# A fourth of x moved from turned to natural order, with its residual rows, weights and expert products rescheduled

### What does this kernel compute?

```python
# x: (32, 64, 1024) = 2048 tokens (batch and channel) of 1024 features
att   = softmax(gelu(gelu(cond @ W0 + b0) @ W1 + b1) @ W2 + b2)     # (32, 8)
agg_w = einsum('bk,koi->boi', att, weight)                          # a 64x64 mix for each batch
agg_b = att @ bias_k
y = einsum('boi,bih->boh', agg_w, x) + agg_b[:, :, None]            # mix of the channels
t = y.reshape(2048, 1024)[:, perm].reshape(2048, 16, 64)            # heads of permuted features
t = einsum('bhm,hmd->bhd', gelu(einsum('bhd,hdm->bhm', t, up)), down)
out = x + t.reshape(2048, 1024)[:, argsort(perm)]
```

### What does the change do?

Quarter 2 becomes natural as quarter 3 was, and the natural mixes run in steps 6 to 21. Residual rows of quarters 2 and 3 are gathered apart, those of quarter 2 in GpSimd's steps 8 to 15, those of quarter 3 in its odd steps 13 to 27. The last weights are loaded in two halves and x in quarters of its columns. The expert products of the other batches (`aggregate_rest`) run before tile 1's mix instead of after tile 2's transposition, and ScalarE copies them out ahead of its first gelu. The first three transpositions use TensorE's transpose instruction on 128 columns; the busy matmuls at the start have the same columns in fewer, wider instructions.

```diff
-NAT_Q = 3
+NAT_Q = 2
-NAT_STEP = 12
+NAT_STEP = 6
-        busy = sb("busy", [P, P], mybir.dt.bfloat16)
+        busy = sb("busy", [P, TW], mybir.dt.bfloat16)
-        LOADS = [(0, 1), (1, 2), (2, 4), (4, CHUNKS)]
+        LOADS = [(0, 1), (1, 2), (2, 4), (4, 6), (6, CHUNKS)]
             def load_x(q, h):
-                sp.dma_start(x_nat[:, q - NAT_Q, :, h * TW:(h + 1) * TW], rows[:, :, h * TW:(h + 1) * TW]
+                sp.dma_start(x_nat[:, q - NAT_Q, :, h * HW:(h + 1) * HW], rows[:, :, h * HW:(h + 1) * HW]
                              ).then_inc(s_x_nat[q][h], 16)
 ...
             tile_upped(2)
+            load_x(2, 0)
             load_bias(1)
+            tile_upped(3)
+            load_up(4)
+            load_dn(4)
+            tile_upped(4)
+            load_x(2, 1)
+            load_bias(2)
             tile_upped(5)
-            load_x(3, 0)
-            tile_upped(CHUNKS - 1)
-            load_bias(2)
-            tile_upped(CHUNKS)
-            load_x(3, 1)
-            tile_upped(CHUNKS + 1)
-            load_bias(3)
+            load_x(2, 2)
             for n in range(NATURAL):
                 put_natural(n)
+                if n == 0:
+                    load_x(2, 3)
+                if n in (2, 4, 6, 8):
+                    load_x(3, n // 2 - 1)
+                if n == 5:
+                    load_bias(3)
 ...
+            def gather_third(c):
+                pool.indirect_dma_start(out=g[:, c, 2, :], out_offset=None, in_=xt_third,
 ...
             def gather_last(c):
-                pool.indirect_dma_start(out=g[:, c, 2:QT, :].rearrange("p q n -> p (q n)"), out_offset=None, in_=xt_last,
+                pool.indirect_dma_start(out=g[:, c, 3, :], out_offset=None, in_=xt_last,
 ...
                 if r < CHUNKS:
                     gather_second(r)
                 elif r < 2 * CHUNKS:
-                    gather_last(r - CHUNKS)
+                    gather_third(r - CHUNKS)
+                if r > 12 and r % 2 and (r - 13) // 2 < CHUNKS:
+                    gather_last((r - 13) // 2)
 ...
+            for bank in range(2):
+                act.wait_ge(s_aggw, 2 + bank)
+                nc.scalar.activation(
+                    mix_w[:, PAIRS:QT * PAIRS, bank * 32:(bank + 1) * 32].rearrange("p a (n o) -> p n a o", n=2),
+                    aggregated_rest(slice(0, P), bank), ACT.Copy).then_inc(s_mixw, 1)
+            nc.scalar.activation(mix_b_row[:, :], ps[0:B, YB, 2 * REST:2 * REST + CH], ACT.Copy).then_inc(s_bias_row, 1)
             for r in range(TILES):
 ...
-                if r == 0:
-                    take_rest()
 ...
                 if i == 0:
+                    if r // CHUNKS == 2:
+                        dve.wait_ge(s_gathered_third[r % CHUNKS], 16)
+                    elif r // CHUNKS == 3:
+                        dve.wait_ge(s_gathered_last[r % CHUNKS], 16)
                     dve.wait_ge(s_down, r + 1)
 ...
-            keep_busy(16)
+            keep_busy(TW, TW, TW, TW)
 ...
-            keep_busy(6)
+            keep_busy(TW, HW)
 ...
-            keep_busy(5)
+            keep_busy(TW, P)
 ...
-            keep_busy(18)
+            keep_busy(TW, TW, TW, TW, HW)
 ...
             def aggregate_rest():
                 pe.wait_ge(s_sel, 2)
-                pe.wait_ge(s_mixw, 1)
                 pe.wait_ge(s_att_t, 1)
+                pe.wait_ge(s_mixb[0], 1)
                 nc.tensor.matmul(ps[0:B, YB, 2 * REST:2 * REST + CH], att_t[half(0), :], cond[half(0), C_BK:C_BK + CH],
-                                 start=True, stop=True).then_inc(s_aggb, 1)
-                pe.wait_ge(s_bias_row, 1)
-                pe.wait_ge(s_mixb[0], 1)
+                                 start=True, stop=True)
 ...
                 for a in range(PAIRS):
                     for i in range(2):
+                        if r < 3:
+                            last = nc.tensor.transpose(ps[:, bank + i, a * DH:(a + 1) * DH],
+                                                       g[half(i), c, q, 2 * a * CH:(2 * a + 2) * CH],
+                                                       cond[half(i), C_ID + i * DH:C_ID + (i + 1) * DH])
+                            continue
 ...
             trans(1)
+            aggregate_rest()
+            mix(1)
             up(0, 0)
-            mix(1)
+            trans(2)
             up(0, 1)
-            trans(2)
-            aggregate_rest()
```

### What does the profiler show before the change?

One profiled execution on the slowest core, in us unless ns is written; L12 is line 12 of the kernel. 1 busy time (PEld: TensorE's weight loads), 2 busy tenths in 40 slices (PEclk: granted clock), 3 DMA queues, 4 the chain that ended last, 5 costly groups with the idle time before them and its releaser, 6 DMA issues.

```text
span 157.2 us, 6371 instructions
## 1 busy us (share of the span) xinstructions
PE 148.0 (94%) x2903; PEld 73.5 (47%) x2903; DVE 79.1 (50%) x130; ACT 70.6 (45%) x79; POOL 62.6 (40%) x69
## 2 busy tenths in 40 slices
PE   7998999999999999999999999999999999999910
PEld 6874645554455544555555555555533333333300
DVE  1152265555665566556767666685544333344410
ACT  3756433444444333344432444323456665444400
POOL 2714134444334334444233442102444565542240
PEclk9999999999999999999999999999999999999985
DMA  4564579534946984568776777331235444452130
GB/s 114 152 204 142 167 140 372 172 129 100 381 145 187 289 303 131 175 199 256 202 198 187 248 250 215 127 137 72 80 126 151 161 157 136 144 176 84 67 133 0
DMA packets 11098, 26.77 MB, mean 170 GB/s; under 512 B 1600, under 2 KB 4032, under 8 KB 11072
## 3 DMA queue, kind: packets, MB, share of 16 engines
q0 software_dynamic: 5632, 18.88, 38.9%
q1 hardware_dynamic: 5296, 7.48, 14.6%
q10 hardware_dynamic: 144, 0.00, 0.1%
HBM read 15.86 MB, written 10.49 MB: 168 GB/s over the span
## 4 chain that ended last, share of the span: by engine, by line
PE 91%; DMA 1%; DVE 1%; POOLq 1%; ACT 1%; POOL 1%; issue 1%; DVEq 0%
PE ps L588 35%; PE ps L611 33%; PE ps L559 7%; PE ps L537 7%; PE ps L514 2%; PE ps L434 2%; DMA cond<-packed 1%; PE ps L620 1%; PE ps L475 1%; POOLq L51 1%; ACT hid L317 1%; POOL out L261 1%; DVE g L410 0%; DVE t L376 0%; PE ps L439 0%
## 5 line engine op out<-in xcount | busy, mean ns | idle before, releaser
L317 ACT ACTIVATE hid<-ps 128x1024 f32<-128x1024 f32 x64 | 62.1, 1022 | 71.0 <-PE ps L588 71.0
L588 PE MATMUL ps<-t,up_w 64*64 64x512 f32 x512 | 61.0, 590 | 0.5 <-DVE t L376 0.5
L611 PE MATMUL ps<-hid,dn 64*64 64x512 f32 x480 | 58.9, 594 | 0.0
L261 POOL DMA_INDIRECT out<-g,idx x32 | 31.1, 971 | 68.7 <-DVE g L404 66.4
L404 DVE TENSOR_TENSOR g<-ps,g 128x512 f32<-128x512 f32 x60 | 41.3, 689 | 30.4 <-PE ps L611 29.9
L588 PEld LDWEIGHTS ps<-t,up_w 64*64 64x64 f32 x512 | 17.4, 134 | 22.7 <-issue 22.7
L362 DVE COPY xp<-ps 128x512 f32<-128x512 f32 x22 | 15.2, 692 | 21.7 <-PE ps L537 21.7
L611 PEld LDWEIGHTS ps<-hid,dn 64*64 64x64 f32 x480 | 14.8, 134 | 18.5 <-issue 9.7
L537 PEld LDWEIGHTS ps<-cond,g 64*64 64x64 f32 x768 | 15.9, 138 | 12.6 <-issue 12.5
L559 PEld LDWEIGHTS ps<-mix_w,xp 64*64 64x64 f32 x768 | 15.6, 135 | 12.8 <-issue 9.5
L376 DVE TENSOR_TENSOR t<-ps,mix_b 128x512 f32<-128x512 f32 x24 | 16.4, 682 | 5.3 <-PE ps L559 5.3
(11 more groups left out here) (47 smaller groups left out, 28.0 us busy)
## 6 DMA issues: line engine op xcount, KB each, us to landing
x_nat<-xn SPq DMA_DIRECT2D x2, 1024.0 KB, 5.4
t_dram<-t_nat SPq DMA_DIRECT2D x8, 256.0 KB, 3.5
mix_b<-bias_dram SPq DMA_DIRECT2D x3, 256.0 KB, 4.1
up_w<-up_l SPq DMA_DIRECT2D x1, 512.0 KB, 5.7
dn<-down_l SPq DMA_DIRECT2D x1, 512.0 KB, 7.5
out<-g,idx POOLq DMA_INDIRECT x32, 2.7
up_w<-up_l SPq DMA_DIRECT2D x2, 128.0 KB, 3.0
dn<-down_l SPq DMA_DIRECT2D x2, 128.0 KB, 3.4
```

Source lines behind the costliest of these rows:

```text
L261: pool.indirect_dma_start(out=out, out_offset=bass.IndirectOffsetOnAxis(ap=idx[:, c, q:q + 1], axis=0), in_=g[:, c, q, :], in_offset=None) ...
L317: nc.scalar.activation(hid[:, r % 2, c, :, :], ps[:, HB + 2 * c:HB + 2 * c + 2, :], ACT.Gelu).then_inc(s_gelu, 1)
L588: last = nc.tensor.matmul(ps[half(j), HB + 2 * n + e, :], up_w[half(e), c, n * P + j * DH:n * P + (j + 1) * DH], t[half(e), r % T_RING, :] ...
L611: last = nc.tensor.matmul(ps[half(e), YB + i, :], dn[half(i), c, e, n, :], hid[half(i), r % 2, n, e, :], start=(n == 0), stop=(n == MC - 1))
```

### How long did it take before?

| | before |
|---|---|
| median of the timed runs | 158.43 us |
| profiled execution's own time / span | 159.08 / 157.2 us |
| granted TensorE clock, mean | 0.985 |
| PE / DVE / ACT / POOL busy | 148.0 / 79.1 / 70.6 / 62.6 us |
| up products, line 588 | 61.0 us |
| down products, line 611 | 58.9 us |
| transpositions, line 537, 24 tiles | 16.0 us, 223 ns mean |
| mixes, line 559, 24 tiles | 15.6 us, 219 ns mean |
| DMA, 26.77 MB | 170 GB/s mean |

### What was expected?

From 12 us to the end TensorE was taken to set the time. The sum was 158.4 - 3.7 (transpositions) - 1.0 (start) + 0.2 (stall) = 153.9 us, range 152.4 to 156.5.

### What happened to the run time?

Change in run time: +1.4%.

The kernel after takes 161.24 us (median of four runs, 160.0 to 162.7) against 158.56 us before in the same comparison: ratio 1.0145, 95% interval 1.0078 to 1.0213. Forecast were 153.9 us, with 156.5 as the upper end.

The account below looks back on a forecast made before the run.

Parts of the forecast that it names:

- Eight transpositions less, 3.7 us: TensorE's steady stretch: eight tiles come in natural order, each without a 0.46 us transposition; main term, counted whole, 3.7 us less.
- The start, 1.0 us: From tile 1's transposition to tile 2's mix: moved products fill the eviction wait, the bias wait goes; 1.0 of 1.77 us counted.
- What is added lies off the path: Eight more stores, loads of x and gathers of t do not set the time; 0.2 us allowed for a short stall.
- The rival, GpSimd falling behind: Four GpSimd issues in steps 13 and 15, t rows 3 us late per quarter: about 160 us; slower by over 0.5%: 0.04.
- 2.9 us: GpSimd's three issues in most of steps 8 to 27, more with gaps, against some 3.4 us for late up and down products.

### Why was the prediction wrong?

**Eight transpositions less, 3.7 us: right.** A turned step takes 4.37 us, the transposition 0.46 of it, and eight are gone.

**The start, 1.0 us: right in kind, too small.** The start's edits alone brought the kernel to 157.01 us, ratio 0.9852 (0.9775 to 0.9929), and 2.1 us off the span. The prediction counted 1.0 of 1.77 us of slack between tile 1's transposition and tile 2's mix. In the changed kernel that stretch takes 4.93 us instead of 6.32, with the expert products in the wait for the first eviction: 1.4 us. Another 0.6 us had been gained ahead of it, where the prediction had no term: tile 1's transposition begins at 10.15 us instead of 10.79, and tile 0's, on 128 columns, passed in 0.55 us instead of 1.06. Nothing of it was given back.

**"What is added lies off the path", with 0.2 us for a stall: this step failed.** The main cause of the slower time is that the first t row of a natural quarter can be gathered only after that quarter's eighth store, and the change leaves three steps from the eighth natural mix to the up products that need the row (step 13 to tile 16, step 21 to tile 24), where the kernel before had five (19 to 24, 17.5 us). (Step r begins with tile r's up products.) From the start of that mix to the up products 10.9 us pass (75.17 to 86.05): 1.6 to the store's issue, 4.9 until GpSimd goes on behind it, 4.4 from there, where without the wait they would have begun at an estimated 85.2 (the start of step 15, 81.34, and 3.9). And since GpSimd issues in order, its wait of 5.24 us for that store also holds the scatters, the residual gathers and the next t rows behind it: tile 17 then waits 1.70 us, tile 16 only 0.59. With the gathers of t freed from the stores, and the bytes, issues and steps as they were, the kernel took 157.43 us instead of 161.24, its ratio to the kernel before 0.9874 (0.9801 to 0.9946) instead of 1.0145. Steps 15 to 23 took 35.26 us instead of 38.91: 3.65 us, more than the 2.0 us by which the change made the span longer. The prediction saw the wait ("The gathers of each natural quarter wait for its eighth store") and did not add the times up against the steps.

**The rival, GpSimd falling behind and t rows 3 us late at each quarter, about 160 us: near in the time, with 0.04 for any loss over 0.5%.** Not 3 us came late at each quarter: tiles 16 and 17 waited 2.3 us together, tile 24 0.77, and other terms made up the rest. Its reason was half right. Not the number of issues makes the rows late, for the same 80 issues were in time once no store held them; the hold makes the queue late, and the issues prolong it: they follow each other at 1.24 to 1.29 us, so that three take 3.8 us of a step of 3.9 and little is caught up. (The prediction set 2.9 us, without the 0.30 us between two issues, against 3.4.) With the residual gathers of quarter 2 moved out of the way, only tile 17's wait went (1.70 us), while tiles 16 and 24 still waited 0.89 and 0.95 us.

**Three small terms were not in the sum.** VectorE's additions of the residual wait for two semaphores instead of one and start 0.07 us later (2.14 us idle before them, 2.07 without), which is in every late step: 3.56 us instead of 3.49. With that wait moved to TensorE, 3.49 came back. The Trainium skill, page "Perfetto Trace Analysis", section "Identifying Dependency Chains", says that an instruction that waits on several engines may get EventSemaphore instructions ahead of it for the further conditions; the trace agrees, with 14 of them, 0.021 us each, on VectorE's queue at the added wait (line 415), one for each tile from 16 to 29; ahead of these additions neither the kernel before nor the one with the wait moved has any. GpSimd's drain at the end took 7.80 us with 80 indirect transfers, 7.15 with 72 and 6.50 with 64: 1.3 us of the change's loss. And TensorE stopped once behind no semaphore, by all signs for want of code: that step took 0.9 us longer.

**The ledger of the spans**: gained 2.1 + 3.7 = 5.8 us; lost 4.6 in steps 15 to 23 (some 3.7 by the late stores, the rest in part by the two semaphores), 0.5 in step 14, the last before the first natural tile's wait (no run shows why), 0.9 by the stop, 0.4 in the last seven steps, 1.3 in the drain, 7.7 in all. That makes 1.9 us longer; measured are 2.0.

**What stays open.** Why TensorE stops behind no semaphore, and, if its code comes late, why that does. With the natural mixes two steps earlier all waits for t rows were gone, but a stop of 2.26 us and a clock of 0.5 after it cost 4.2 us in the profile, and the kernel took 161.73 us. Leaving out 3 MB of x loads left stops of 1.23 and 2.01 us; wide transposes with fewer instructions left one of 1.56. In the 2.26 us case no packet of the queue for instructions moved for over 6 us while the DMA engines were nearly full, and TensorE went on 1.3 us after the packet that started at 43.1 us and took 1.0; whether the data ahead of it or the request itself was late wasn't told apart. The Trainium skill, page "Runtime: NRT & Kernel Launch", section "Instruction fetch mechanics", has code fetched in blocks of 16 KiB by the engine's own DMA queue, at a cost "mostly hidden". The trace agrees on a queue of its own for instructions, with one packet of 0.02 MB in that stop, but not on the cost, if these stops are it: 0.5 to 2.3 us each.

### What carries over to other kernels?

When a buffer goes through DRAM, add up the way from the last producer to the first consumer (eviction, store, gather) and set it against the number of steps between them; a queue that issues in order passes on a late store to everything behind it. Count terms at the end as well: every indirect transfer of GpSimd lengthens its drain. A wait taken away can bring another: look at the trace after each removal before the gain is booked.

### What did the runs show of the hardware?

GpSimd's drain at the end grows by 0.08 us for each indirect transfer of the program (6.50, 7.15 and 7.80 us with 64, 72 and 80), whether a transfer brings one row of 2 KB or 4 KB for each partition, and not with the number of semaphores (7.80 with 24 fewer).

TensorE can stop for 0.5 to 2.3 us in the middle of a group of matmuls, behind no semaphore. In the ten such stops of these profiles it went on 1.2 to 1.5 us after a packet of the queue for instructions had ended, which points to its own code. After a stop of 2.26 us in one run the granted clock went to 0.65 and 0.50 in the stretches of 2 us from 46 and 48 us, in which TensorE was busy throughout; after one of 2.01 us in another run it stayed at full speed.

A second wait ahead of an addition on VectorE cost 0.07 us in each late step (3.56 us instead of 3.49).

A transpose on 128 columns that passes in 0.39 us instead of 0.46 made a turned step no shorter: 4.45 us against 4.37.
